# A shared ending for the last four output blocks, and the first two weight blocks computed in two halves around the last transposes of the opening

## The chip, the cores and the metric

The kernel runs as one launch on the 8 cores of one Trainium2 chip. Each core has TensorE (PE, with its weight loads as PEld), VectorE (DVE), ScalarE (ACT), GpSimd (POOL) and SyncE (SP), each with its own instruction stream, and 16 DMA engines that serve the queues of SP, ACT and POOL. The metric is the device time of the slowest core in microseconds (us). A lower time is better.

## The reference, cut to what matters

```
xn  = layernorm(x)                                  # x: (4, 4096, 1024) float32
k, v, r = xn @ Wk.T, xn @ Wv.T, sigmoid(xn @ Wr.T)
kv  = k * v
state[t+1] = decay * state[t] + kv[t]               # a scan over the 4096 tokens
wkv[t]     = state[t] + exp(time_first) * kv[t]
s   = (r * wkv) @ Wo.T
W_mix = sum over 8 ids of weights[i] * W[ids[i]]    # 8 of 32 matrices 1024 x 1024
g   = silu(xn @ W_mix.T + b_mix)
out = x + s * g
```

## The kernel before

Two cores share one of the four sequences. The core with the even number takes tokens 0 to 2559 (`FIRST`: five chunks of 512 tokens, all of them "main"). The core with the odd number takes tokens 2560 to 4095 (`SECOND`: three main chunks), and ahead of them runs five "warm" chunks over the tokens 0 to 2559, in which only k, v and the scan are computed, so that it has the state at its start. There is no exchange between cores. Both programs stand in every engine's stream: `either` (L629) branches on the parity of the core's number. The odd program stands first and is fallen into; an even core jumps over it at the start, and an odd core jumps over the even program when it has finished (the branch is L630 in the trace, the end of the block L635).

Work goes by chunk `c` and by block `eb` of 128 of the 1024 features. A **product** is eight matmuls of 128x128 weights by 512 tokens into one PSUM bank (`product`, L244). For each block PE makes pk (keys) and pv (values), and in a main chunk pr as well. ACT copies pk to `k_sb`, DVE multiplies it with pv (L394) and scans (L401). Tokens come in tiles of 128 rows; SP loads a tile, DVE takes its statistics (`stats`, L343), POOL makes scale and shift (`scale_and_shift`), ACT normalizes (`normalize`, L461, into `xn`), PE transposes (`transposes`, eight of 128x128), and ACT copies the result to `xnt` (`keep_transposed`).

**The opening** is the first chunk's four tiles: PE spins on zeros, transposes tile 0, 1, 2 and 3 with three spin matmuls behind each, and DVE copies the transposed tiles to `xnt` (ACT half of the last one, semaphore `a_head`). Then the first chunk's eight weight blocks follow (k and v columns on an odd core, k, v and r on an even one), each loaded by POOL (`load_w`, semaphore `q_w[eb]`), with the transposes of tiles 4 to 7 after blocks 4 to 7. SP asks for tiles 4 to 8 when `q_w[2]` to `q_w[6]` have landed (L540).

**The end** is the list `rest`: per output block a product of the mixed weights (`w_m`, kind "g") and, for kind "f", a product of `w_o` as well; ACT applies silu (L516), DVE multiplies and adds x (L452, L456), SP stores (L551). On an odd core `rest` has 24 entries of kind "f"; on an even core 24 of "g" and 16 of "f". The last entry's second product is made in two halves, each stored on its own (L558), and SP then waits for the stores (L563, L565) before it leaves the program.

## Time and profile before

| what | value |
|---|---|
| median of 3 runs | 405.29 us (403.68 to 405.77) |
| the profiled execution's own time | 401.45 us |
| its longest span, first to last instruction (core 3) | 399.8 us |
| PE busy on core 3 | 379.3 us (95%) |
| DVE busy on core 3 | 254.9 us (64%) |
| ACT busy on core 3 | 146.7 us (37%) |
| POOL busy on core 3 | 65.5 us (16%) |

A span is counted on each core from its own first instruction. Times in the rows are microseconds from there. A row with a `q` behind the engine's name (SPq) is the engine's sequencer: a wait, a branch or the issue of a DMA. A number in brackets at a row's end is the idle time of the engine just before the row, with what ended it.

### The profile page before, as it was taken

To read this page: it belongs to the slowest core of one execution; us is meant where nothing else is said; L and a number is where in the kernel's file an instruction comes from. 1 tells how busy PE (TensorE), PEld (TensorE's weight loads), DVE (VectorE), ACT (ScalarE), POOL (GpSimd) and SP (SyncE) were. 2 spreads that over 40 slices of the span, in tenths; PEclk is the share of its full clock that TensorE was granted. 3 is DMA by queue.
4 is the path that set the end of the run, shared out by engine and by line. 5 is a ranking of instruction groups with operands and counts; after the bars stand their busy time and mean duration, and the time that the engine had idled before them with its cause. 6 is when DMAs were issued, how large, how long until landed. Compare 5 with 4: busy or idle time off the path is not lost.

```text
span 399.8 us, 6570 instructions; the slowest of 8 cores (391.8 to 399.8 us)
## 1 busy us (share of the span) xinstructions
PE 379.3 (95%) x2012; PEld 175.0 (44%) x2012; DVE 254.9 (64%) x428; ACT 146.7 (37%) x195; POOL 65.5 (16%) x129
## 2 busy tenths in 40 slices
PE   3799889999999999999999999999999999999992
PEld 1344344444444454444444444444444444444441
DVE  3647787876876876777777787656766434444431
ACT  2413654444445445436434444332222322211120
POOL 2603332132133133122122122010000000000000
PEclk9999999999999999999999999999999999999998
DMA  6999638764564999857257419795400255455421
GB/s 203 177 195 223 206 112 176 193 113 120 155 120 126 217 202 208 178 128 161 66 116 134 70 11 198 156 234 106 87 3 0 83 157 151 145 150 157 133 80 60
DMA packets 16794, 55.13 MB, mean 138 GB/s; under 512 B 2032, under 2 KB 2288, under 8 KB 14448
## 3 DMA queue, kind: packets, MB, share of 16 engines
q0 software_dynamic: 4800, 25.17, 36.1%
q1 hardware_dynamic: 11664, 29.37, 22.9%
q8 instruction: 19, 0.31, 0.3%
q14 instruction: 23, 0.19, 0.2%
q10 hardware_dynamic: 288, 0.10, 0.1%
HBM read 73.50 MB, written 6.29 MB: 200 GB/s over the span
## 4 chain that ended last, share of the span: by engine, by line
PE 85%; DMA 8%; DVE 1%; SPq 1%; issue 1%; POOL 1%; ACT 1%; DVEq 0%; POOLq 0%; ACTq 0%
PE pv L246 35%; PE pk L246 25%; PE pk L324 10%; PE pr L246 10%; DMA xbuf<-x 3%; PE pt L240 3%; DMA w_kvr<-w 3%; PE pm L259 2%; DMA outr<-x 2%; SPq L630 1%; DVE s_st L348 1%; ACT xn L464 0%; SPq L526 0%; POOL s_rstd L576 0%; POOL s_nmr L579 0%
## 5 line engine op out<-in xcount | busy, mean ns | idle before, releaser
L246 PE MATMUL pk<-xnt,w_kvr 128*128 128x512 bf16 x512 | 121.1, 379 | 1.7 <-ACT xnt L469 1.4
L246 PE MATMUL pv<-xnt,w_kvr 128*128 128x512 bf16 x512 | 120.9, 379 | 0.0
L401 DVE TENSOR_TENSOR_SCAN y_sb<-s_dec,carry,kv_sb 128x512 f32<-128x512 f32 x64 | 82.2, 1285 | 5.5 <-DVE kv_sb L394 0.5
L394 DVE TENSOR_TENSOR kv_sb<-k_sb,pv 128x512 f32<-128x512 f32 x64 | 44.0, 688 | 51.2 <-PE pv L246 49.8
L246 PEld LDWEIGHTS pv<-xnt,w_kvr 128*128 128x128 bf16 x512 | 50.0, 98 | 60.5 <-issue 0.4
L246 PEld LDWEIGHTS pk<-xnt,w_kvr 128*128 128x128 bf16 x512 | 47.6, 98 | 59.7 <-issue 9.2
L490 ACT COPY k_sb<-pk 128x512 f32<-128x512 f32 x64 | 37.4, 585 | 61.1 <-PE pk L246 61.1
L246 PE MATMUL pr<-xnt,w_kvr 128*128 128x512 bf16 x192 | 45.4, 379 | 0.0
L324 PE MATMUL pk<-xnt,w_m 128*128 128x512 bf16 x192 | 45.4, 379 | 0.0
L246 PE MATMUL pv<-outr,w_o 128*128 128x512 bf16 (+1 forms) x192 | 44.5, 375 | 0.0
L516 ACT ACTIVATE k_sb<-pk,s_bias 128x512 f32<-128x512 f32 x24 | 16.5, 688 | 62.4 <-PE pk L324 62.4
L495 ACT ACTIVATE r_sb<-pr 128x512 bf16<-128x512 f32 x24 | 14.3, 597 | 65.8 <-PE pr L246 65.8
L469 ACT COPY xnt<-pt 128x1024 bf16<-128x1024 bf16 x28 | 28.3, 1010 | 26.8 <-PE pt L240 26.8
L573 POOL TENSOR_SCALAR s_vep<-s_mv 128x1 f32<-128x1 f32 x32 | 5.9, 186 | 168.7 <-DVE s_mv L354 168.6
L348 DVE BATCH_NORM_STATS2 s_st<-outr 128x6 f32<-128x512 f32 x40 | 25.7, 685 | 6.8 <-DMA outr<-x 6.6
L464 ACT ACTIVATE xn<-outr,s_nmr,s_rstd 128x1024 bf16<-128x1024 f32 x20 | 24.8, 1238 | 11.7 <-POOL s_nmr L579 11.7
L324 PEld LDWEIGHTS pk<-xnt,w_m 128*128 128x128 bf16 x192 | 18.8, 98 | 22.6
L246 PEld LDWEIGHTS pr<-xnt,w_kvr 128*128 128x128 bf16 x192 | 18.8, 98 | 22.7
L246 PEld LDWEIGHTS pv<-outr,w_o 128*128 128x128 bf16 x192 | 18.8, 98 | 22.0
L579 POOL TENSOR_SCALAR s_nmr<-s_mv,s_rstd 128x1 f32<-128x1 f32 x32 | 25.4, 795 | 5.6 <-POOL s_rstd L576 5.6
L452 DVE TENSOR_TENSOR kv_sb<-k_sb,pv 128x512 f32<-128x512 f32 x12 | 8.3, 688 | 21.6 <-PE pv L246 20.1
L240 PE MATMUL pt<-s_ident,xn 128*128 128x128 bf16 x232 | 18.1, 222 | 3.3 <-ACT xn L464 3.3
(54 smaller groups left out, 207.2 us busy)
## 6 DMA issues: line engine op xcount, KB each, us to landing
wst<-wsel POOLq DMA_DIRECT2D x16, 1024.0 KB, 9.6
outr<-x SPq DMA_DIRECT2D x20, 512.0 KB, 5.2
xbuf<-x SPq DMA_DIRECT2D x12, 512.0 KB, 7.9
xbuf<-xt SPq DMA_DIRECT2D x24, 256.0 KB, 3.3
w_kvr<-w POOLq DMA_DIRECT2D x8, 512.0 KB, 10.2
yt<-kv_sb SPq DMA_DIRECT2D x12, 256.0 KB, 2.3
yt<-y_sb SPq DMA_DIRECT2D x11, 256.0 KB, 2.1
w_kvr<-w POOLq DMA_DIRECT2D x2, 1024.0 KB, 17.6
```

Of the source, the lines that this page charges most:

```text
L240: tr = e.transpose(to[:, db * P:(db + 1) * P], xn[t % 2][:, db * P:(db + 1) * P], s_ident[:])
L246: mm = e.matmul(bank[:, lo:hi], weights[:, base + db * P: base + (db + 1) * P], moving[:, db * CH + lo: db * CH + hi], start=(db == 0), st ...
L324: mm = e.matmul(pk[gi % 2][:], w_m[:, db * D + ob * P: db * D + (ob + 1) * P], xnt[m][:, db * CH:(db + 1) * CH], start=(db == 0), stop=(db ...
L348: e.bn_stats(s_st[t % 2][:, 6 * h:6 * (h + 1)], row_buf[half.rows_at(t)][:, h * CH:(h + 1) * CH]).then_inc(v_stat, 1)
L394: e.tensor_tensor(out=kv_sb[n % 2][:], in0=k_sb[n % 2][:], in1=pv[n % 2][:], op=ALU.mult).then_inc(v_kv, 1)
L401: e.tensor_tensor_scan(out=y_sb[n % 2][:, 1:1 + CH], data0=s_dec[:, eb:eb + 1].broadcast_to((P, CH)), data1=kv_sb[n % 2][:], initial=carry ...
L464: e.activation(xn[t % 2][:], row_buf[half.rows_at(t)], AF.Identity, bias=s_nmr[t % 2][:], scale=s_rstd[t % 2][:]).then_inc(a_norm, 1)
L469: e.copy(transposed(half, t), pt[:].rearrange("p (d t) -> p d t", t=P)).then_inc(a_xnt, 1)
L490: e.copy(k_sb[n % 2][:], pk[n % 2][:]).then_inc(a_k, 1)
L495: e.activation(r_sb[n % 2][:], pr[n % 2][:], AF.Sigmoid).then_inc(a_r, 1)
L516: e.activation(k_sb[gi % 2][:], pk[gi % 2][:], AF.Silu, bias=s_bias[:, ob:ob + 1]).then_inc(a_silu, 1)
L579: e.tensor_scalar(out=s_nmr[t % 2][:], in0=s_mv[t % 2][:, 0:1], scalar1=s_rstd[t % 2][:], scalar2=-1.0, op0=ALU.mult, op1=ALU.mult).then_i ...
```

## The change

The first two weight blocks' k and v products are each made in two halves of 256 tokens. The first half of the tokens (tiles 0 and 1) is multiplied between the transposes, the second half after them; the spin matmuls behind tiles 1, 2 and 3 are gone. To that end DVE copies tile 0 ahead of the statistics of tile 3, the last tile's second half goes to the bank `pt`, and an odd core asks for tiles 4 to 8 at `q_w[0, 1, 2, 3, 5]` (even cores as before).

The last four entries of `rest` are now the blocks 4 to 7 of the last main chunk on both kinds of core, with the same buffers, columns (`cols`) and semaphores of their own, so that DVE's and SP's part of them is one piece of code behind the branch (`vector_ending`, `sync_ending`). An odd core's DVE and SP jump over the even program ahead of these four entries. PE and ACT keep theirs inside the branch. On even cores the order of `rest` changes from eight times g f g g f to twelve times g f g and four f.

```
+FIRST = Half(0, 5, 2, 6, [2, 3, 4, 5, 6], list(range(12, 38, 2)) + [44, 52, 60], [], [28, 32],
+SECOND = Half(5, 3, 3, 2, [0, 1, 2, 3, 5],
...
-        for t in range(TPC):
-            transposes(t, head_bank[t], head_bank[t] if t < TPC - 1 else last_head_bank)
-            mm = spin(3)
-        mm.then_inc(t_warm, 1)
+        rows = xnt[half.xnt_slot(0)]
+        transposes(0, head_bank[0], head_bank[0])
+        spin(3).then_inc(t_warm, 1)
+        transposes(1, head_bank[1], head_bank[1])
+        e.wait_ge(v_xnt, 2)
+        e.wait_ge(q_w[0], 16)
+        product(pk[0], w_kvr, 0, rows, 0, HC)
+        transposes(2, head_bank[2], head_bank[2])
+        product(pv[0], w_kvr, D, rows, 0, HC)
+        e.wait_ge(q_w[1], 16)
+        product(pk[1], w_kvr, W_EB, rows, 0, HC)
+        transposes(3, head_bank[3], last_head_bank)
+        product(pv[1], w_kvr, W_EB + D, rows, 0, HC)
+        e.wait_ge(a_head, 1)
+        e.wait_ge(v_xnt, TPC)
+        product(pk[0], w_kvr, 0, rows, HC, CH).then_inc(t_k, 1)
+        product(pv[0], w_kvr, D, rows, HC, CH).then_inc(t_v, 1)
+        product(pk[1], w_kvr, W_EB, rows, HC, CH).then_inc(t_k, 1)
+        product(pv[1], w_kvr, W_EB + D, rows, HC, CH).then_inc(t_v, 1)
...
+        stats(0)
+        stats(1)
+        stats(2)
+        keep_first(0)
+        stats(3)
+        for t in range(1, TPC):
+            keep_first(t)
...
             elif before is None:
-                e.wait_ge(q_w[t - 2], 16)
+                e.wait_ge(q_w[half.x_after[t - TPC]], 16)
...
         @block.vector
         def _(e):
             either(e, vector_program)
+            vector_ending(e)
...
             load_rows(e, 0, 0)
             either(e, sync_program)
+            sync_ending(e)
```

PE's order in the opening of an odd core, in which pk0, pv0, pk1 and pv1 are the banks of the first two weight blocks, pt, pm, pr0 and pr1 take transposes, and wst0 is the spin's zeros. Before:

```order
L240 MATMUL pm<-s_ident,xn1 128x128 x7
L230 MATMUL pk0<-wst0 128x512 x3
L240 MATMUL pr0<-s_ident,xn0 128x128 [waits a_norm]
L240 MATMUL pr0<-s_ident,xn0 128x128 x7
L230 MATMUL pk0<-wst0 128x512 x3
L240 MATMUL pr1<-s_ident,xn1 128x128 [waits a_norm]
L240 MATMUL pr1<-s_ident,xn1 128x128 x3
L240 MATMUL pv0<-s_ident,xn1 128x128 x4
L230 MATMUL pk0<-wst0 128x512 x3
L246 MATMUL pk0<-xnt3,w_kvr 128x512 [waits a_head,v_xnt,q_w0]
L246 MATMUL pk0<-xnt3,w_kvr 128x512 x7
L246 MATMUL pv0<-xnt3,w_kvr 128x512 x8
```

And now:

```order
L259 MATMUL pm<-s_ident,xn1 128x128 x7
L265 MATMUL pk0<-xnt3,w_kvr 128x256 [waits v_xnt,q_w0]
L265 MATMUL pk0<-xnt3,w_kvr 128x256 x7
L259 MATMUL pr0<-s_ident,xn0 128x128 [waits a_norm]
L259 MATMUL pr0<-s_ident,xn0 128x128 x7
L265 MATMUL pv0<-xnt3,w_kvr 128x256 x8
L265 MATMUL pk1<-xnt3,w_kvr 128x256 [waits q_w1]
L265 MATMUL pk1<-xnt3,w_kvr 128x256 x7
L259 MATMUL pr1<-s_ident,xn1 128x128 [waits a_norm,v_xnt]
L259 MATMUL pr1<-s_ident,xn1 128x128 x3
L259 MATMUL pt<-s_ident,xn1 128x128 x4
L265 MATMUL pv1<-xnt3,w_kvr 128x256 x8
```

The waits for the first two weight blocks, which stood behind all transposes, now stand ahead of those of tiles 2 and 3; even cores run the same order.

SP's loads of the tiles 1 to 8 on an odd core. Before:

```order
L526 DMA outr2<-x 128x1024
L526 DMA outr3<-x 128x1024 x2
L526 DMA outr4<-x 128x1024 [waits q_w2]
L526 DMA outr4<-x 128x1024 [waits q_w3]
L526 DMA xbuf0<-x 128x1024 [waits q_w4]
L526 DMA xbuf1<-x 128x1024 [waits q_w5]
L526 DMA xbuf2<-x 128x1024 [waits q_w6]
```

And now:

```order
L584 DMA outr2<-x 128x1024
L584 DMA outr3<-x 128x1024 x2
L584 DMA outr4<-x 128x1024 [waits q_w0]
L584 DMA outr4<-x 128x1024 [waits q_w1]
L584 DMA xbuf0<-x 128x1024 [waits q_w2]
L584 DMA xbuf1<-x 128x1024 [waits q_w3]
L584 DMA xbuf2<-x 128x1024 [waits q_w5]
```

Each of the tiles 4 to 7 is asked for two weight blocks earlier, tile 8 one earlier.

DVE's last rows in the odd program and its branch out of it (the rows behind the branch belong to the even program). Before:

```order
L452 TENSOR_TENSOR y_sb0<-k_sb0,pv0 128x512 [waits a_silu,q_out2,t_s]
L456 TENSOR_TENSOR y_sb0<-y_sb0,xbuf2 128x512 [waits v_sg,q_xt4]
L435 TENSOR_TENSOR y_sb1<-k_sb1,pv1 128x256 [waits a_silu,q_out3,q_xt5,t_s]
L440 TENSOR_TENSOR y_sb1<-y_sb1,xbuf2 128x256 [waits v_sg]
L435 TENSOR_TENSOR y_sb1<-k_sb1,pr0 128x256 [waits t_s]
L440 TENSOR_TENSOR y_sb1<-y_sb1,xbuf2 128x256 [waits v_sg]
L630 UNCONDITIONAL_BRANCH
```

And now:

```order
L484 TENSOR_TENSOR kv_sb1<-kv_sb1,xbuf1 128x512 [waits v_sg,q_xt3]
L480 TENSOR_TENSOR y_sb0<-k_sb0,pv0 128x512 [waits a_silu,q_out2,t_s]
L484 TENSOR_TENSOR y_sb0<-y_sb0,xbuf2 128x512 [waits v_sg,q_xt4]
L480 TENSOR_TENSOR y_sb1<-k_sb1,pv1 128x512 [waits a_silu,q_out3,t_s]
L484 TENSOR_TENSOR y_sb1<-y_sb1,xbuf2 128x512 [waits v_sg,q_xt5]
L698 UNCONDITIONAL_BRANCH
```

The branch now stands behind the twentieth entry instead of the last one; SP's branch has moved in the same way, to ahead of its last stores.

## Rows read from the trace of the kernel before

**Rows 1.** Spans and mean granted TensorE clock of three cores.

```profile
core 3: 399.8 us, clock 0.996
...
core 6: 393.3 us, clock 0.991
core 7: 398.8 us, clock 0.993
```

**Rows 2.** Timeline of core 3 at its end: start, duration, engine, line, operation.

```profile
392.38 1.19 SPq L558 DMA_DIRECT2D yt<-y_sb  x2
```

**Rows 3.** Sequencer rows by line, core 3: duration ns min/median/max, first and last start.

```profile
L565 SPq EVENT_SEMAPHORE  x2: 17/17/17, 394.1 to 396.8; - x2
...
L630 DVEq COMPARE_BRANCH  x2: 50/54/57, 3.8 to 392.8; - x2
L630 SPq COMPARE_BRANCH  x2: 43/46/49, 4.2 to 396.8; - x2
...
L635 DVEq DRAIN  x1: 22/22/22, 395.6 to 395.6; - x1
L635 SPq DRAIN  x1: 9/9/9, 399.6 to 399.6; - x1
```

**Rows 4.** The same view of the even core 6.

```profile
L565 SPq EVENT_SEMAPHORE  x2: 17/17/17, 392.1 to 393.0; - x2
...
L635 SPq DRAIN  x1: 7/7/7, 393.1 to 393.1; - x1
```

**Rows 5.** Timeline of DVE on core 3 in the last entries.

```profile
381.68 0.69 DVE L452 TENSOR_TENSOR kv_sb<-k_sb,pv 128x512 f32<-128x512 f32 x1 [1.90 <-PE pv L246]
...
385.13 0.69 DVE L452 TENSOR_TENSOR kv_sb<-k_sb,pv 128x512 f32<-128x512 f32 x1 [1.90 <-PE pv L246]
```

**Rows 6.** Timeline of PE on core 3, opening to second chunk.

```profile
13.05 1.01 PE L240 MATMUL pm<-s_ident,xn 128*128 128x128 bf16 x8 [0.52 <-ACT xn L464]
...
19.15 1.89 PE L246 MATMUL pk<-xnt,w_kvr 128*128 128x512 bf16 x8 [0.39 <-ACT xnt L478]
...
47.05 0.61 PE L240 MATMUL pt<-s_ident,xn 128*128 128x128 bf16 x8 [1.38 <-ACT xn L464]
...
50.95 0.61 PE L240 MATMUL pt<-s_ident,xn 128*128 128x128 bf16 x8
52.91 1.89 PE L246 MATMUL pk<-xnt,w_kvr 128*128 128x512 bf16 x8 [1.35 <-ACT xnt L469]
```

**Rows 7.** Core 3: SP's issues of tiles 4 and 8, tile 8's landing, DMA share.

```profile
21.00 0.33 SPq L526 DMA_DIRECT2D outr<-x  x1
...
37.74 0.33 SPq L526 DMA_DIRECT2D xbuf<-x  x1
...
xbuf<-x SPq DMA_DIRECT2D x1, 512.0 KB, 6.6
...
21.00:44.30 23.30, 22.39 (x116) 10.28 (x114) 14.24 (x23) 7.79 (x10) 3.89 (x9) 1.00 1.02 231
```

**Rows 8.** Timeline of PE on core 6 in its opening.

```profile
16.71 1.01 PE L240 MATMUL pt<-s_ident,xn 128*128 128x128 bf16 x8 [4.54 <-ACT xn L464]
...
22.88 0.39 PE L240 MATMUL pv<-s_ident,xn 128*128 128x128 bf16 x4
...
24.30 1.89 PE L246 MATMUL pk<-xnt,w_kvr 128*128 128x512 bf16 x8 [0.39 <-ACT xnt L478]
```

**Rows 9.** Core 6: POOL's issues of two weight blocks, each one's time to landing.

```profile
13.16 0.66 POOL L592 DMA_DIRECT2D w_kvr<-w  x1 [5.88 <-issue]
...
15.40 0.62 POOL L592 DMA_DIRECT2D w_kvr<-w  x1 [0.17 <-issue]
...
w_kvr<-w POOLq DMA_DIRECT2D x1, 768.0 KB, 8.1
...
w_kvr<-w POOLq DMA_DIRECT2D x1, 768.0 KB, 11.1
```

**Rows 10.** Core 6 by stretch: PE, PEld, DVE, ACT, POOL busy, granted clock, DMA.

```profile
15.30:22.00 6.70, 5.29 (x31) 3.18 (x32) 3.04 (x6) 4.57 (x4) 5.07 (x13) 0.50 0.99 163
```

More of the change, by code:

```diff
@@ L38, with __init__ @@
 class Half:
-    def __init__(self, n_warm, n_main, lead, ring_from, mix_slots, wr_slots, wo_slots, ahead, rest):
+    def __init__(self, n_warm, n_main, lead, ring_from, x_after, mix_slots, wr_slots, wo_slots, ahead, rest):
         self.n_warm = n_warm
@@ L53, in __init__, with cols, xt_at @@
         self.ahead = ahead
-        self.rest = rest
+        self.rest = rest + [("f", n_main - 1, ob) for ob in range(NB - N_END, NB)]
+        self.n_rest = len(rest)
+    def cols(self, m):
+        return (m + MAX_MAIN - self.n_main) * CH
+    def xt_at(self, gi):
+        return (gi - self.n_rest) % 6
     def xnt_slot(self, c):
@@ L176, in build_program @@
     q_out = [sem(f"q_out{i}") for i in range(4)]
+    q_pre = [sem(f"q_pre{i}") for i in range(N_END)]
+    q_xt_end = [sem(f"q_xt_end{i}") for i in range(N_END)]
+    q_end = [sem(f"q_end{i}") for i in range(N_END - 1)]
     q_last = [sem(f"q_last{i}") for i in range(2)]
@@ L357, in vector_program, with keep_first @@
         e.memset(carry[:], 0.0).then_inc(v_zero, 1)
-        for t in range(TPC):
-            stats(t)
-        for t in range(TPC):
+        def keep_first(t):
             e.wait_ge(t_tr, t + 1)
@@ L426, in vector_program @@
         si = len(half.ahead)
-        for gi, (kind, m, ob) in enumerate(half.rest):
+        for gi, (kind, m, ob) in enumerate(half.rest[:half.n_rest]):
             e.wait_ge(a_silu, gi + 1)
@@ L454, in vector_program, with vector_ending @@
             e.wait_ge(v_sg, gi + 1)
-            e.wait_ge(q_xt[gi % 6], 16 * (gi // 6 + 1))
+            e.wait_ge(q_xt[half.xt_at(gi)], 16 * (gi // 6 + 1))
             e.tensor_tensor(out=out_sb[gi % 4], in0=out_sb[gi % 4],
-                            in1=xt_sb[gi % 6], op=ALU.add).then_inc(v_y, 1)
+                            in1=xt_sb[half.xt_at(gi)], op=ALU.add).then_inc(v_y, 1)
+    def vector_ending(e):
+        for j in range(N_END - 1):
+            e.wait_ge(a_end, j + 1)
+            e.wait_ge(q_pre[j], 16)
+            e.wait_ge(t_end, j + 1)
+            e.tensor_tensor(out=out_sb[j], in0=k_sb[j % 2][:], in1=pv[j % 2][:],
+                            op=ALU.mult).then_inc(v_sg_end, 1)
+            e.wait_ge(v_sg_end, j + 1)
+            e.wait_ge(q_xt_end[j], 16)
+            e.tensor_tensor(out=out_sb[j], in0=out_sb[j], in1=xt_sb[j],
+                            op=ALU.add).then_inc(v_y_end, 1)
+        j = N_END - 1
+        e.wait_ge(a_end, j + 1)
+        e.wait_ge(q_pre[j], 16)
+        e.wait_ge(q_xt_end[j], 16)
+        for i, bank in enumerate((pv[j % 2], pr[0])):
+            e.wait_ge(t_end, j + i + 1)
+            e.tensor_tensor(out=out_sb[j][:, i * HC:(i + 1) * HC],
+                            in0=k_sb[j % 2][:, i * HC:(i + 1) * HC],
+                            in1=bank[:, i * HC:(i + 1) * HC],
+                            op=ALU.mult).then_inc(v_sg_end, 1)
+            e.wait_ge(v_sg_end, j + i + 1)
+            e.tensor_tensor(out=out_sb[j][:, i * HC:(i + 1) * HC],
+                            in0=out_sb[j][:, i * HC:(i + 1) * HC],
+                            in1=xt_sb[j][:, i * HC:(i + 1) * HC],
+                            op=ALU.add).then_inc(v_y_end, 1)
     def scalar_program(e, half):
```

110 lines of the change are left out of this document (58 added, 52 removed).

## The prediction, made before the changed kernel ran

> **What bounds the kernel now.** I read the spans of all cores first, then the end of the slowest core, then PE's timeline in the opening, and last the DMA queues there. All four odd cores take 398.8 to 399.8 us, all four even ones 391.8 to 393.3; the page is of core 3, the slowest, and core 6 is the slowest even one [rows 1]. So two bounds stand 6.5 us apart: an odd core can lose at most that much before an even one decides, and what an even core loses counts only beyond it. Between opening and end PE is never idle for more than about 0.1 us at a time on either kind of core, so what is won or lost in the opening is carried to the end unchanged. What remains to be read is the two ends of each program.
>
> The end of an odd core: its last two stores are issued at 392.4 and 0.85 us later [rows 2]. SP's last wait is over at 396.8, and then SP needs until 399.6 from its branch to the DRAIN behind the block [rows 3]. On core 6 the same step, which falls through, takes 0.1 us, from 393.0 to 393.1 [rows 4]. DVE pays the same for its own branch, 392.8 to 395.6 [rows 3], but nobody waits for it.
>
> The opening of an odd core: the first product starts at 19.15, the second chunk at 52.91. The sixteen products and four sets of transposes between would take about 29.5 us; PE waits for tile 6's normalized rows (1.38 of idle at 47.05), shorter at tiles 4 and 5, and for the copy of tile 7 at the chunk's end (1.35) [rows 6]. Behind that stand the DMA engines: from 21.0 to 44.3 their mean busy share reads 1.02, which is full [rows 7].
>
> **The change, part by part.**
>
> *The exit of an odd core.* SP's branch moves ahead of the last stores. The 2.7 us between its branch and the DRAIN [rows 3] become the 0.1 us of a core that falls through [rows 4]: **-2.6 us**. What hides the moved branches: SP has nothing queued behind its own but the next store, a step of 3.45 us later (distance of two rows of DVE) [rows 5]. DVE works 1.55 us of each step and idles 1.90 [rows 5]; a branch of 2.8 us makes its entry 21 about 0.5 to 0.9 us late. Queued behind it are only DVE's own last entries; who waits is PE, which overwrites that pv two entries later, 5.2 us after the first one was ready, and ACT with `k_sb`. The multiply takes 0.69, so the cover is 4.5 us, and DVE catches up 1.9 us per step. Without that cover PE would wait for the rest. Even at twice the branch's price (5.6) PE would wait for nothing, so I take zero. PE's own branch stays where it is, and so should the landing of the last store, 3.6 us after its issue (393.2 to 396.8); the store before it took 1.7 (392.4 to 394.1) [rows 2, 3], so up to 1.9 more could be won there on an odd core.
>
> *The opening of an odd core.* Four half products move ahead of 19.15, at best 4 x 0.86 = 3.45 us. But the first needs tile 1 copied (about 15.1, when weight block 0 has landed as well), and by then PE has been idle since 13.9, where it spun before. At 13.05 eight transposes take 1.01 us, at 47.05 0.61 [rows 6]: at the first PE was still at 1.2 GHz, at the second at 2.4. Before, the spin brought it up; if now it stays low until 18 to 21 (an estimate), the third weight block starts at 24.7 to 26.2 instead of 26.05 (19.15 + 4 x 1.73): a gain between 1.4 and nothing. At full clock from the start it would be 2.5. So the half products are worth little here.
>
> The earlier loads of x decide instead. Tile 4 is asked for when block 2 has landed (21.00), tile 8 when block 6 has (37.74): beside tiles of x the weight blocks land 4.2 us apart [rows 7]. The engines are full until 44.3, when tile 8 lands (37.74 + 6.6) [rows 7]. The order of the transfers changes, their sum doesn't: tile 6 is asked for two blocks earlier and lands some 8 us earlier, so the wait at 47.05 goes; the weights behind it land later, and the last to land is no longer tile 8 but weight block 7, at about the same 44.3. What is late next is weight block 7: its two products (3.45) and the step from tile 7's transposes to the second chunk, 50.95 to 52.91 = 1.96 [rows 6], give 44.4 + 3.45 + 1.96 = 49.8. PE's own sum with the low clock gives 26.2 + 6 x 3.45 + 3 x 0.44 + 1.96 = 50.2. I take 50.2 against 52.91: **-2.7 us**. Bounds: 49.0 (-3.9), if block 7 lands one us earlier and the clock rises early, to 52.9 (0), if it lands 3 us later. The other odd cores are built alike and lie within 1 us [rows 1], so all four come to about 399.8 - 2.6 - 2.7 = **394.5**.
>
> *The opening of an even core.* Here weight blocks land later, as each has a third more: on core 6 block 0 at 13.16 + 8.1 = 21.3, block 1 at 15.40 + 11.1 = 26.5 [rows 9]. Before, the first product started at 24.30 and block 1 was asked for 5.2 us later, so its landing cost nothing. Now PE waits for block 1 **ahead of** tile 3's transposes. From 26.5: half product 0.9, transposes of tile 3 0.6, copy and semaphores 1.0 (22.88 + 0.39 to 24.30) [rows 8], four half products 3.45, and the two pr products, which stay whole behind them, 3.45: the third block starts at 35.9 or 36.0. Before it was 24.30 + 6 x 1.73 = 34.7. So an even core **loses 1.3 us**. The other even cores have the same sum and shorter spans. I add 0.3 for a part of the first half products at the low clock. Bounds of this term: +1.0 (block 1 half a us earlier) to +4.7 (below). Core 6: 393.3 + 1.6 = **394.9**.
>
> *At nothing:* the columns of xt and yt, the new semaphores, SP's nine waits instead of six (0.05 each, while the last store flies), tile 0's copy ahead of tile 3's statistics (0.6 us of DVE in a wait for tile 3's load; on an even core it may wait for tile 0's transposes, but the wait for block 1 covers that), and the order of `rest` on an even core: PE's work is the same, a g takes 1.73 and DVE 1.55.
>
> *The sum.* Odd cores 394.5, even ones 394.9: the even ones become the slowest, 4.9 us under 399.8. The profiled execution took 401.45, 1.65 more than its span; with the same margin it would be 396.5. The median of the runs shown is 405.29, so I forecast 405.29 - 4.9 = **400.4 us**.
>
> **The rivals.**
>
> *1. The low clock lasts longer on even cores.* On core 6 PE spun until 12.2, idled for 4.54 us [rows 8], and from 15.3 to 22.0 the granted clock reads 0.50 [rows 10], that is 1.2 GHz. The new wait for block 1 is 1 to 3 us of idle, and the spins between the transposes are gone. The price: a stretch like that one (6.7 us) costs half its length, 3.4 us on top of 1.3: 393.3 + 4.7 = 398.0, -1.8, **403.5**. Against it: the new gap is shorter than that one. The Trainium skill says the same of the cause (TensorE: Matmul & The Clock Gate, Part 1): "the default state is throttled, and activity releases the throttle". By that rule the spins taken out would be paid for here; core 6's row agrees that an idle PE falls back.
>
> *2. One of the two gains on odd cores is missing:* the weights come so much later that the second chunk starts at 52.9 as before, or the exit costs the same because another branch or fetch takes its place. Either leaves -2.6 or -2.7: **402.6**. For the first speaks that the engines are full; for the second, that DVE's and SP's new position behind the branch has not been run.
>
> *3. Even cores lose nothing* because block 1 lands in time, and odd cores gain both: the slowest is core 6 at 393.3, -6.5, **398.8**. The landing times [rows 9] speak against it.
>
> *4. Slower.* An even core holds 1.2 GHz through the opening and into the first chunk, since PE is kept waiting there for weights. It decides as soon as an even core loses more than 6.5 us, that is 1.3 and half of a low stretch of over 10.4 us; to be over 0.5% slower it takes 14.5 us of it. With 16 us: 393.3 + 9.3 = 402.6, +2.8, **408.1**. Against it: behind block 1 the weights are ahead of PE on even cores, and the low stretch that I have a row for is 6.7 us long [rows 10].
>
> *5. The change doesn't do what it says:* both gains fail, **405** within a us.
>
> **How the numbers follow.** Forecast (-4.2 to -5.8) 0.55; rival 1 0.15, of which half lands within 0.5% (2.0 us, about what a measurement of this kernel can tell from no change); rival 2 0.14; rival 3 0.07; rival 4 0.05; rival 5 0.04. Faster: 0.55 + 0.08 + 0.14 + 0.07 = 0.84; same 0.07 + 0.04 = 0.11; slower 0.05. The range holds the forecast, rivals 2 and 3 and the better half of rival 1: from 398.4, rival 3's time and a little of the runs' own spread, to 403.2.
>
> **What would show it.** In the new profile an odd core's SP should go from its last wait to the DRAIN in 0.1 us, with a branch of about 2.7 us on SP and DVE near 370 and no idle of PE behind it. The odd cores' second chunk should start near 50, with PE waiting for weights ahead of blocks 5 or 7 and no longer for tile 6. On even cores PE should stand idle ahead of pk1's first half, and the first full block should start 1 to 2 us later than before. Odd and even spans should lie within 1 us of each other. The forecast is wrong if even cores still lie several us under the odd ones (then block 1's wait costs less), or if the granted clock of an even core reads 0.5 beyond 30 us.

## The result, and the profile after

The changed kernel took 398.88 us (median of 4 runs, 398.44 to 400.45) against 404.49 us for the kernel before on the same chip (4 runs, 402.87 to 405.77). The ratio is 0.9883, with a 95% interval of 0.9851 to 0.9914: faster, by 4.7 us going by the ratio. Run again on another chip (e5 below), it took 398.29 us against 402.81, ratio 0.9889 (0.9871 to 0.9907). The forecast was a step of 4.9 us. Two executions of before and one of e1 took 35 to 76 us longer, with the cores of one die at a lower clock, and are left out of every figure.

The profiled execution of the changed kernel took 398.44 us. Its spans, to set beside [rows 1] (a core and its span, then its mean granted clock):

```profile
core 1: 396.7 us, clock 0.981
...
core 3: 395.0 us, clock 0.997
core 4: 396.8 us, clock 0.995
...
core 7: 396.7 us, clock 0.985
```

The 6.5 us between odd and even cores are gone, and an even core, 4, is the slowest, with two odd cores 0.1 us behind it. Each run lists all eight spans, so the two kinds can be followed over all runs: on the second chip the median odd span went from 400.3 to 395.1 us and the median even one from 392.9 to 395.1. The time is the longest of the eight spans and 1.65 us; that longest span was an odd core's in all 11 runs of before, and in 3 of 6 runs of the changed kernel.

**The exit of an odd core**, to set beside [rows 3]. Sequencer rows by line on core 3 (duration in ns, first and last start in us); L633 is SP's wait for the last two stores, L698 the branches, L703 the end of the block:

```profile
L698 DVEq COMPARE_BRANCH  x2: 50/54/57, 3.3 to 377.2; - x2
...
L698 SPq COMPARE_BRANCH  x2: 43/46/49, 4.5 to 378.3; - x2
...
L633 SPq EVENT_SEMAPHORE  x2: 17/17/17, 392.4 to 394.8; - x2
...
L703 SPq DRAIN  x1: 7/7/7, 394.8 to 394.8; - x1
```

SP's last wait and its DRAIN read the same 394.8; in [rows 3] they stood at 396.8 and 399.6. Both branches stand near 378 now. What they cover is seen in the timelines of DVE and of PE there (start, duration; in brackets the idle time ahead of the row and what ended it):

```profile
377.16 0.69 DVE L484 TENSOR_TENSOR y_sb<-y_sb,xbuf 128x512 f32<-128x512 f32 x1 [0.17 <-DVE y_sb L480]
380.59 0.69 DVE L492 TENSOR_TENSOR kv_sb<-k_sb,pv 128x512 f32<-128x512 f32 x1 [2.73 <-PE pv L265]
...
383.20 0.69 DVE L492 TENSOR_TENSOR kv_sb<-k_sb,pv 128x512 f32<-128x512 f32 x1 [1.07 <-PE pv L265]
```

```profile
377.75 1.89 PE L265 MATMUL pv<-outr,w_o 128*128 128x512 bf16 x8
379.48 1.89 PE L356 MATMUL pk<-xnt,w_m 128*128 128x512 bf16 x8
381.21 1.89 PE L265 MATMUL pv<-outr,w_o 128*128 128x512 bf16 x8
```

DVE's idle time ahead of entry 21 is 2.73 instead of the 1.90 of [rows 5], so it comes 0.83 us late, makes it good in the next step (1.07), and PE's rows have no idle time at all.

**The opening of an odd core.** PE on core 3, to set beside [rows 6]:

```profile
12.74 1.01 PE L259 MATMUL pm<-s_ident,xn 128*128 128x128 bf16 x8 [1.13 <-ACT xn L519]
17.04 1.86 PE L265 MATMUL pk<-xnt,w_kvr 128*128 128x256 bf16 x8 [3.29 <-DVE xnt L397]
...
26.97 1.89 PE L265 MATMUL pk<-xnt,w_kvr 128*128 128x512 bf16 x8
...
49.03 0.61 PE L259 MATMUL pt<-s_ident,xn 128*128 128x128 bf16 x8
50.99 1.24 PE L265 MATMUL pk<-xnt,w_kvr 128*128 128x512 bf16 x5 [1.35 <-ACT xnt L524]
```

The wait for tile 6 is gone and the second chunk starts at 50.99 instead of 52.91. But PE waits for no later weight block here: it waits 3.29 us for DVE's copy of tile 1 ahead of the first half product, and the third block starts at 26.97, later than the 26.05 of before. DVE on core 3 shows why:

```profile
11.96 0.67 DVE L397 COPY xnt<-pt 128x1024 bf16<-128x1024 bf16 x1
14.54 1.28 DVE L384 BATCH_NORM_STATS2 s_st<-outr 128x6 f32<-128x512 f32 x2 [1.92 <-DMA outr<-x]
...
16.12 0.67 DVE L397 COPY xnt<-pm 128x1024 bf16<-128x1024 bf16 x1
```

Tile 1's transposes are done by 13.8, but its copy stands in DVE's order behind the statistics of tile 3, and these wait for tile 3's rows, which landed at 14.38. Core 5, where they landed at 12.43, shows more of what the forecast had in mind:

```profile
15.41 1.03 PE L265 MATMUL pk<-xnt,w_kvr 128*128 128x256 bf16 x8 [1.93 <-DVE xnt L397]
...
23.51 1.89 PE L265 MATMUL pk<-xnt,w_kvr 128*128 128x512 bf16 x8
...
31.58 1.89 PE L265 MATMUL pk<-xnt,w_kvr 128*128 128x512 bf16 x8 [0.56 <-DMA w_kvr<-w]
...
36.89 1.89 PE L265 MATMUL pk<-xnt,w_kvr 128*128 128x512 bf16 x8 [1.25 <-DMA w_kvr<-w]
...
50.16 1.89 PE L265 MATMUL pk<-xnt,w_kvr 128*128 128x512 bf16 x8 [1.35 <-ACT xnt L524]
```

Here weights hold PE ahead of blocks 4 and 5 (0.56 and 1.25 us), not of block 7, and the second chunk starts at 50.16. On cores 1 and 7 the third block started at 27.70 and 28.75 and the second chunk at 52.69 and 52.78, no better than before (52.14 and 51.89).

**The opening of an even core.** PE on core 6, to set beside [rows 8]:

```profile
21.17 1.87 PE L265 MATMUL pk<-xnt,w_kvr 128*128 128x256 bf16 x8 [1.29 <-DMA w_kvr<-w]
...
26.48 1.03 PE L265 MATMUL pk<-xnt,w_kvr 128*128 128x256 bf16 x8 [0.97 <-DMA w_kvr<-w]
...
35.83 1.89 PE L265 MATMUL pk<-xnt,w_kvr 128*128 128x512 bf16 x8
```

The second and third rows are the half product of block 1 behind its wait and the third block, 35.83 against 34.7 before (24.30 + 6 x 1.73 in [rows 8]). On core 4 the same three places (the second row is the first second-half product), and then the stretch behind the wait by its granted clock, in the columns of [rows 10]:

```profile
27.36 1.59 PE L265 MATMUL pk<-xnt,w_kvr 128*128 128x256 bf16 x8 [2.60 <-DMA w_kvr<-w]
...
31.21 1.04 PE L265 MATMUL pk<-xnt,w_kvr 128*128 128x256 bf16 x8
...
38.16 1.89 PE L265 MATMUL pk<-xnt,w_kvr 128*128 128x512 bf16 x8
```

```profile
20.85:27.68 6.83, 2.84 (x29) 2.26 (x28) 1.49 (x4) 2.48 (x2) 3.74 (x8) 1.00 1.02 151
27.68:31.09 3.41, 3.41 (x22) 2.62 (x20) 1.17 (x11) 0.79 (x2) 0.00 (x0) 0.50 0.98 142
```

After 2.60 us of idle the granted clock fell to 0.50 (1.2 GHz) for 3.41 us. From block 1's landing (27.23) to the third block core 4 takes 10.93 us, core 6 9.49; in the trace of before the same distance was 8.0 to 8.2 on the four even cores, so the wait by itself costs 1.3 to 1.5 us.

### The profile page after: what moved, and what is told of

Read it like the earlier page. It is cut to its first block, busy times and chain, and to the rows that moved or that the text cites. A ratio compares the mean times of both kernels' runs of the same rounds, so it can differ in the third digit from the quotient of the medians.

```text
span 396.7 us, 6621 instructions; the slowest of 8 cores (394.3 to 396.8 us)
## 1 busy us (share of the span) xinstructions
PE 377.7 (95%) x2035; PEld 178.3 (45%) x2035; DVE 254.8 (64%) x428; ACT 146.3 (37%) x195; POOL 65.7 (17%) x129
## 4 chain that ended last, share of the span: by engine, by line
PE 93%; DMA 3%; SPq 1%; DVE 1%; issue 0%; ACT 0%; DVEq 0%; ACTq 0%
PE pv L265 38%; PE pk L265 29%; PE pk L356 10%; PE pr L265 10%; PE pt L259 3%; DMA outr<-x 3%; PE pm L278 2%; SPq L698 1%; DVE s_st L384 0%; SPq L584 0%; PE pr L259 0%; ACT xnt L524 0%; DVE y_sb L504 0%; ACT k_sb L573 0%; DVE xnt L397 0%
## 5 line engine op out<-in xcount | busy, mean ns | idle before, releaser
L265 PE MATMUL pk<-xnt,w_kvr 128*128 128x512 bf16 (+1 forms) x528 | 122.4, 375 | 6.2 <-DVE xnt L397 4.8
L265 PE MATMUL pv<-xnt,w_kvr 128*128 128x512 bf16 (+1 forms) x528 | 122.2, 375 | 0.0
L265 PEld LDWEIGHTS pv<-xnt,w_kvr 128*128 128x128 bf16 x528 | 52.0, 99 | 59.2
L265 PEld LDWEIGHTS pk<-xnt,w_kvr 128*128 128x128 bf16 x528 | 49.5, 99 | 63.0 <-issue 13.6
L436 DVE TENSOR_TENSOR kv_sb<-k_sb,pv 128x512 f32<-128x512 f32 x64 | 44.0, 687 | 49.3 <-PE pv L265 47.9
L265 PE MATMUL pr<-xnt,w_kvr 128*128 128x512 bf16 x192 | 45.4, 379 | 0.0
L356 PE MATMUL pk<-xnt,w_m 128*128 128x512 bf16 x192 | 45.4, 379 | 0.0
L550 ACT ACTIVATE r_sb<-pr 128x512 bf16<-128x512 f32 x24 | 14.3, 597 | 65.8 <-PE pr L265 65.8
L647 POOL TENSOR_SCALAR s_nmr<-s_mv,s_rstd 128x1 f32<-128x1 f32 x32 | 25.6, 801 | 5.6 <-POOL s_rstd L644 5.6
L259 PEld LDWEIGHTS pt<-s_ident,xn 128*128 128x128 bf16 x236 | 15.6, 98 | 8.2 <-issue 1.6
L460 DVE TENSOR_TENSOR outr<-kv_sb,r_sb 128x512 bf16<-128x512 f32 x24 | 16.6, 692 | 4.1 <-DVE kv_sb L454 4.1
```

The lines of the kernel that those rows point to most:

```text
L259: tr = e.transpose(to[:, db * P:(db + 1) * P], xn[t % 2][:, db * P:(db + 1) * P], s_ident[:])
L265: mm = e.matmul(bank[:, lo:hi], weights[:, base + db * P: base + (db + 1) * P], moving[:, db * CH + lo: db * CH + hi], start=(db == 0), st ...
L356: mm = e.matmul(pk[gi % 2][:], w_m[:, db * D + ob * P: db * D + (ob + 1) * P], xnt[m][:, db * CH:(db + 1) * CH], start=(db == 0), stop=(db ...
L436: e.tensor_tensor(out=kv_sb[n % 2][:], in0=k_sb[n % 2][:], in1=pv[n % 2][:], op=ALU.mult).then_inc(v_kv, 1)
L460: e.tensor_tensor(out=outr[m][:, eb * CH:(eb + 1) * CH], in0=kv_sb[n % 2][:], in1=r_sb[n % 2][:], op=ALU.mult).then_inc(v_outr, 1)
L647: e.tensor_scalar(out=s_nmr[t % 2][:], in0=s_mv[t % 2][:, 0:1], scalar1=s_rstd[t % 2][:], scalar2=-1.0, op0=ALU.mult, op1=ALU.mult).then_i ...
```

## The experiments

All ran beside the kernel before on the same chip. Odd and even are the medians of the four spans of that kind over the runs of a kernel (4 to 8 each, 10 to 12 of before), in us.

| kernel | ratio to before (95%) | odd | even |
|---|---|---|---|
| before (beside each group) | 1 | 400.0 to 400.3 | 392.4 to 392.9 |
| e1: ending alone | 0.994 (0.992 to 0.9961) | 397.1 | 393.3 |
| e2: ending, earlier x | 0.9927 (0.9909 to 0.9945) | 395.8 | 392.4 |
| e3: ending, half products | 0.9936 (0.9916 to 0.9957) | 397.4 | 394.9 |
| e5: the changed kernel (all three) | 0.9889 (0.9871 to 0.9907) | 395.1 | 395.1 |
| e4: changed, tile 1 copied first | 0.99 (0.988 to 0.992) | 395.1 | 395.8 |
| e7: even cores, block 1 whole | 0.9893 (0.9877 to 0.9908) | 395.6 | 393.9 |
| e8: even cores, spins in the wait | 0.9913 (0.9898 to 0.9927) | 395.1 | 395.8 |
| e6: e4 with the old opening on even cores | 0.9864 (0.985 to 0.9878) | 395.0 | 392.8 |
| e10: e6 with more spins on odd cores | 0.9864 (0.9843 to 0.9885) | 394.4 | 392.9 |
| e12: e10 with more spins on even cores | 0.9866 (0.9836 to 0.9896) | 394.9 | 393.3 |
| e11: branches behind the last store | 0.9932 (0.9912 to 0.9952) | 397.0 | 394.4 |

**e1, e2, e3: the parts of the change on odd cores.** e1 takes the whole new opening out of the changed kernel, e2 only the half products, e3 only the earlier loads of x. In e1 and e2, on PE and DVE (e1 also has the second piece, which is all of e3):

```
-        product(pk[0], w_kvr, 0, rows, 0, HC)
-        transposes(2, head_bank[2], head_bank[2])
...
+        for t in range(TPC):
+            transposes(t, head_bank[t], head_bank[t] if t < TPC - 1 else last_head_bank)
+            mm = spin(3)
+        mm.then_inc(t_warm, 1)
...
-        stats(2)
-        keep_first(0)
-        stats(3)
+        for t in range(TPC):
+            stats(t)
```

```
-SECOND = Half(5, 3, 3, 2, [0, 1, 2, 3, 5],
+SECOND = Half(5, 3, 3, 2, [2, 3, 4, 5, 6],
```

> The shared ending alone: the opening of the kernel before (whole products behind all four sets of transposes, spins between them, DVE's old order, x asked for behind weight blocks 2 to 6 on both kinds of core). Theory A (the prediction): the exit of an odd core is worth 2.6 us and nothing else moves, so odd spans fall from about 399.3 to 396.7, even ones stay near 392.5, the time falls by 2.6 us (ratio 0.9935). Theory B (the branch is only paid elsewhere: DVE's late entry 21 makes PE wait, or the branch's fetch holds up a store): odd spans stay above 398 and PE shows an idle time of 1 us or more near 378.

> The shared ending and the earlier loads of x on odd cores, with the old opening on PE and DVE (no half products). Theory A (the prediction): the x loads alone are worth 2.7 us on an odd core, the second chunk there starts at 50.2 instead of 52.9, odd spans come to 394.1, even cores keep 392.5, so this kernel is as fast as the changed one or up to 2 us faster: 5.0 to 5.5 us under before (ratio 0.987), 0 to 2 us under the changed kernel. Theory B (the half products carry the gain on odd cores, since the wait for tile 6 would have been short anyway): the second chunk starts at 52 or later, the time is 2 us or more above the changed kernel (ratio to before 0.992 or more).

> The changed kernel, but odd cores ask for x behind weight blocks 2 to 6 as before; the half products and the shared ending stay. Theory A: the wait for tile 6 ahead of its transposes returns on odd cores, their second chunk starts at 52.5 to 53.5, odd spans come to 396.7 to 397.5 on the median; even cores read as in the changed kernel (394.3 to 396.8); the time is 1 to 2 us above the changed kernel (ratio to before 0.991). Theory B (the half products give the odd cores their gain): second chunk near 50 to 51, the same time as the changed kernel.

Measured: e1 is 2.4 us faster than before by its ratio, with odd spans 3.1 us shorter and even ones 0.4 longer: theory A, the exit is worth what the profile said. e2 reads like its theory B (second chunk at 51.8 or later, 0.9927), as if the half products carried the gain, and e3 in its odd spans like its theory A (397.4), as if the earlier loads did. Each of the two edits of the opening, put on e1, is worth next to nothing in time (0.994 to 0.9927 and to 0.9936), while both together give 0.9889. In odd spans: the earlier loads alone -1.3, the half products alone +0.3, both -2.0 (e5, on another chip, where before read 0.2 us more). PE's rows say why. First e2, core 3: tile 3's transposes, and the second chunk.

```profile
19.59 0.59 PE L257 MATMUL pr<-s_ident,xn 128*128 128x128 bf16 x4 [1.40 <-ACT xn L503]
...
53.34 1.89 PE L263 MATMUL pk<-xnt,w_kvr 128*128 128x512 bf16 x8 [1.35 <-ACT xnt L508]
```

Then e3, core 3: the first half product, tile 6's transposes and the second chunk.

```profile
15.39 1.03 PE L265 MATMUL pk<-xnt,w_kvr 128*128 128x256 bf16 x8 [1.52 <-DVE xnt L397]
...
47.61 0.61 PE L259 MATMUL pt<-s_ident,xn 128*128 128x128 bf16 x8 [1.38 <-ACT xn L519]
...
53.47 1.89 PE L265 MATMUL pk<-xnt,w_kvr 128*128 128x512 bf16 x8 [1.35 <-ACT xnt L524]
```

In e2 nothing holds PE behind the opening any more, but the opening itself ends late: tile 3's rows landed at 13.5 to 16.3 on the four odd cores, the third block started at 27.7 to 31.4, and the second chunk follows 24.0 us behind it on every one of them. In e3 the third block starts early (23.54 on core 3), and tiles 4 to 7 hold PE as before: the wait for tile 6 reads 1.38, the value of [rows 6]. So there are two bounds, one behind the other. The old x loads hold the second chunk near 52 or later (51.6 at the earliest in any trace with them); PE's own chain holds it at 24.0 us behind the third block. Each edit lifts one of them.

**e4: DVE's order.**

```
         keep_first(0)
+        keep_first(1)
         stats(3)
-        for t in range(1, TPC):
+        for t in range(2, TPC):
             keep_first(t)
```

> The changed kernel, but DVE copies tile 1 as well as tile 0 ahead of the statistics of tile 3. In the changed kernel's trace the copy of tile 1 stood behind these statistics, which waited for tile 3's load (to 14.38 on core 3), and the first half product started at 17.04 instead of the 15.1 of the prediction. Theory A (that place in DVE's order cost it): tile 1 is copied near 14, the first half product of an odd core starts at 15.1 to 15.6, as soon as weight block 0 has landed, and the third block starts 1 to 1.5 us earlier where PE's clock stays low, at 25.5 to 26.5; odd spans fall by up to 1 us, even ones stay, so the time moves by 0 to -1 us. Theory B (PE waits for the weights and the clock, whatever DVE does): third block and spans as in the changed kernel.

On core 3 DVE copies tile 1 at 13.65, though tile 3 landed as late as in the changed kernel (14.5), and PE's first half product now waits for weight block 0 and for nothing else:

```profile
13.65 0.69 DVE L397 COPY xnt<-pm 128x1024 bf16<-128x1024 bf16 x1 [1.49 <-PE pm L259]
```

```profile
15.28 1.86 PE L265 MATMUL pk<-xnt,w_kvr 128*128 128x256 bf16 x8 [1.73 <-DMA w_kvr<-w]
```

The first half product starts at 15.1 to 16.2 on the four odd cores (15.5 to 18.1 in e5), the third block at 24.7 to 26.3 (26.2 to 27.8 in e5), the second chunk at 49.8 to 51.5 (50.4 to 51.9). Theory A holds for the place in DVE's order, but the median odd span doesn't move (395.1). Nor could the time show a gain: the edit stands in the even program too, even spans read 395.8 (394.9 in e3 on the same chip), and the longest span was an even core's in all 6 runs. In its trace the third block came 10.9 us behind block 1 on three even cores and 10.2 on the fourth; whether DVE's order there has a part in that is not shown.

**e5 to e8: the even cores.** e5 is the changed kernel again. e6 gives even cores their old opening (and odd ones e4's order). e7 leaves the halves of block 0 on even cores, makes block 1 whole, and puts its wait behind tile 3's transposes; e8 fills the wait for block 1 with spins. The core of each edit, in this order (`half.wr_at` is empty on even cores):

```
+        if half.wr_at:
...
+        else:
+            for t in range(TPC):
+                transposes(t, head_bank[t], head_bank[t] if t < TPC - 1 else last_head_bank)
+                mm = spin(3)
```

```
-        e.wait_ge(q_w[1], 16)
-        product(pk[1], w_kvr, W_EB, rows, 0, HC)
+        if half.wr_at:
+            e.wait_ge(q_w[1], 16)
+            product(pk[1], w_kvr, W_EB, rows, 0, HC)
         transposes(3, head_bank[3], last_head_bank)
...
+        lo = HC if half.wr_at else 0
+        e.wait_ge(q_w[1], 16)
+        product(pk[1], w_kvr, W_EB, rows, lo, CH).then_inc(t_k, 1)
```

```
         product(pv[0], w_kvr, D, rows, 0, HC)
+        if not half.wr_at:
+            spin(10, 1)
         e.wait_ge(q_w[1], 16)
```

> The changed kernel as it is, for runs on the same chip as the others of this call. Both theories: ratio to before 0.988 (0.985 to 0.991); median span of odd cores 395.1, of even cores 394.6; the slowest core is an odd one in about half of the runs. On an even core whose clock is at full speed the third block starts 9.5 us behind the landing of weight block 1, and 10.9 us where the granted clock falls to half after that wait.

> Odd cores: the changed kernel with DVE's copy of tile 1 ahead of the statistics of tile 3. Even cores: the opening of the kernel before, with whole products behind all transposes and the spins between them. Theory A (the half products cost even cores 1.7 to 2 us, because PE waits for block 1 ahead of tile 3's transposes, and give odd cores 0.7 and more only together with the earlier x): even spans go back to a median of 392.5 to 393, odd ones stay at a median of 395, the slowest core is an odd one in nearly all runs, the mean of the longest span is 395.8, so the time is about 1 to 1.5 us under the changed kernel (ratio to before 0.985). Theory B (even cores have become slower from something else in the change, the new order of their last entries or the columns): even spans stay at 394.5 or more and the time stays as in the changed kernel.

> The changed kernel, but on even cores only the first weight block is made in halves; tile 3's transposes come ahead of the wait for block 1, and block 1's products are whole, behind block 0. Odd cores unchanged. Theory A (the place of the wait for block 1): the third block of an even core starts about 7.0 us behind block 1's landing at most (two whole products and the two pr products, 4 times 1.73) instead of 9.5, which is 33 to 34.5 here; even spans come to 392.5 to 393.5; the time falls by up to 0.5 us only, since odd cores then decide (mean of the longest span 397). Theory B (the spins that were taken out: PE idles and its clock falls): even cores keep a stretch at half clock behind the wait, their third block starts 36 or later and the spans stay at 394.5 or more.

> The changed kernel, with ten spin matmuls on even cores ahead of their wait for block 1 (into the bank that block 1's first product opens anyway), so that PE is busy there instead of idle. Theory B (rival 1 of the prediction, the clock falls in that wait): no even core shows half clock behind the landing of block 1, the third block starts 9.5 us behind it on all four; even spans fall by up to 1.4 us on the cores that would have fallen back, by 0.5 on the median. Theory A: the third block stands 9.5 us behind block 1 on nearly all cores with or without the spins, and even spans stay at a median of 394.6; the spins cost nothing.

e5 came as expected: the third block started 9.5 and 9.6 us behind block 1 on cores 4 and 2, and 10.9 on cores 0 and 6, whose granted clock fell behind the wait (to 0.50 from 26.0 to 29.4, and 25.6 to 29.1). In the four traces with this opening on even cores (the changed kernel, e3, e5, e11) six of sixteen cores fell back in this way, at 10.9 us, and the other ten took 9.5 to 9.6. e6 bears out theory A: even spans go back to 392.8, which is before's value, so neither the order of their last entries nor the columns cost anything, and the half products cost an even core 2.3 us. The time is 397.45 us (397.33 to 397.6) against 398.29 of e5 on the same chip.

In e7 even spans lie between (393.9). Core 4, the half product of block 0 behind the wait for its weights, its second half, and the third block:

```profile
21.44 1.03 PE L265 MATMUL pk<-xnt,w_kvr 128*128 128x256 bf16 x8 [1.89 <-DMA w_kvr<-w]
...
25.17 1.03 PE L265 MATMUL pk<-xnt,w_kvr 128*128 128x256 bf16 x8 [0.93 <-ACT xnt L537]
...
33.82 1.89 PE L265 MATMUL pk<-xnt,w_kvr 128*128 128x512 bf16 x8
```

The wait for block 1 (landed at 26.5) is gone, and the third block starts 12.5 us behind block 0's landing (21.3), where e5 took 14.6 to 16.3, and the kernel before 12.8 to 14.7 over its two traces (that of the prediction and e9). So far theory A. But on cores 2 and 6 the granted clock stayed at 0.50 until 25.9 and 26.1, and there it took 14.1 and 14.4: theory B has a share too, and the clock of the half products is that share.

In e8 no even core fell to half clock behind its wait, as theory B expected, and yet even spans grew to 395.8 and the ratio is no better than e5's (0.9913 against 0.9889, with ranges that overlap a little), which no theory expected. Core 4, whose block 1 landed at 25.8:

```profile
25.18 2.81 PE L247 MATMUL pk<-wst 128*128 128x512 bf16 x10
27.83 1.04 PE L265 MATMUL pk<-xnt,w_kvr 128*128 128x256 bf16 x8
```

The ten spins run until 27.8 and PE comes to block 1 two us after its landing (0.7 to 2.1 on the four even cores): where they run on like this, they cost more than the clock would have. The price of the clock by itself is read from e5, 10.9 against 9.5, 1.4 us on the cores that fall.

**e9: the kernel before, once more**, unchanged.

> The kernel before, once more, for its opening on another execution. In the profile that the prediction read, tile 3's rows landed at 11.8 to 12.5 on all four odd cores, the third block started at 25.3 to 26.3 and the second chunk at 51.9 to 53.0; in the traces of the later runs tile 3 landed anywhere from 11.5 to 16.3. Theory C (that profile was an early one; the landing of tile 3 scatters from run to run whatever the opening): here tile 3 lands behind 13.5 on at least two odd cores, their third block starts at 27 or later, and their second chunk 24.0 behind it or later. Theory D (the change itself makes tile 3 land later): it lands at 11.5 to 12.6 on all four again.

402.01 us. Tile 3 landed at 12.1, 13.1, 12.4 and 11.1, the third block started at 25.9, 27.3, 26.0 and 24.9, the second chunk at 53.6, 52.1, 51.8 and 52.5. Theory C falls in its numbers, and D is not shown either. Over the traces of the other kernels there are two kinds of start: where tile 0's rows land at 4.6 to 4.9 after a core's first instruction, tile 3's land at 11.9 to 16.3 (28 odd cores, all but two of them behind 13.5); where they land at 5.4 or later, at 11.5 to 14.8 (20 odd cores). All eight odd cores of the two traces of before are of the second kind. Why is open. Against the change as its cause stands e1, which shares before's opening: two of its odd cores were of the first kind, and its odd spans came down by no less than the exit is worth.

**e10, e12: spins against the low clock.**

```
             transposes(0, head_bank[0], head_bank[0])
-            spin(3).then_inc(t_warm, 1)
+            spin(6).then_inc(t_warm, 1)
             transposes(1, head_bank[1], head_bank[1])
+            spin(4)
```

```
-        spin(8)
+        spin(8 if half.wr_at else 20)
```

> The kernel with the old opening on even cores and tile 1 copied ahead of tile 3's statistics on odd ones, and in addition six spin matmuls instead of three behind tile 0's transposes and four behind tile 1's on odd cores, so that PE is not idle ahead of the first half product. Theory E (the half products gain little on odd cores because PE runs them at half clock): the granted clock rises earlier, near 15 instead of 18 to 22, the third block starts at 23.5 to 25 instead of 25.4 to 26.6, the second chunk of all odd cores starts at 49.8 to 50.3, where weight block 7 holds it; odd spans fall to a median of 394.3, and the time falls by up to 0.6 us. Theory F (the low clock no longer matters, weight block 7 decides): second chunk and odd spans as without the spins (50.5 to 51.2, median 395.0).

> The kernel with the old opening on even cores and tile 1 first and more spins on odd ones, and now twenty spin matmuls instead of eight ahead of tile 0's transposes on even cores, where PE stood idle for 5.8 us (12.5 to 18.6 on core 0) and the granted clock was at half from 16.2 to 23.0 on that core, 15.8 to 19.2 and 15.9 to 22.7 on two others. Theory B (the low clock behind PE's idle time costs even cores): no even core falls to half clock before 25, its first product starts up to 1 us earlier behind weight block 0, even spans fall from a median of 392.9 to 392.3 and the mean of the longest even span from 395.2 to 394.6; the time falls by 0.3 us or less, since the odd cores' longest span is 395.2 on the mean too. Theory A (even cores are late because weight block 0 lands late, from 20 to 24 in the traces): even spans stay as they are.

In e10 PE on core 3 has no idle time to speak of ahead of the first half product, which now runs at full clock (1.03 us instead of 1.86); weights hold it at block 4 (the forecast had blocks 5 or 7), and the second chunk starts at 49.57:

```profile
15.09 1.03 PE L265 MATMUL pk<-xnt,w_kvr 128*128 128x256 bf16 x8 [0.19 <-DVE xnt L408]
...
24.68 1.89 PE L265 MATMUL pk<-xnt,w_kvr 128*128 128x512 bf16 x8
...
32.29 1.89 PE L265 MATMUL pk<-xnt,w_kvr 128*128 128x512 bf16 x8 [0.54 <-DMA w_kvr<-w]
```

Second chunks start at 49.6 to 50.5 on the four odd cores (50.5 to 51.2 in e6), and odd spans read 394.4 against 395.0: in PE's rows this is theory E. In the spans it isn't settled: e12 has the same odd program, ran on e6's chip, and reads 394.9 there, with second chunks at 50.3 to 51.2. The time is 397.07 us, the lowest median of all, but the ratio is e6's, since even cores decide half of its runs. In e12 one even core of four shows half clock ahead of its first product, where three did in e10, and even spans stayed as they were (393.3): theory A of its two. e6, e10 and e12 cannot be told apart; all three lie about 0.25% under the changed kernel, e6 with a range that meets e5's only at its lower end.

**e11: what the last store of an odd core waits for.** Against the changed kernel, at the end of PE's and of ACT's program:

```
+        if half.wr_at:
+            e.wait_ge(q_last[1], 16)
```

> The changed kernel, but on odd cores PE and ACT wait for the landing of the last store ahead of their branch out of the odd program. In the changed kernel that branch is taken while the last store is on its way: a transfer of 16 KB of instructions starts 0.6 us behind the store's issue, lasts 1.47 us, and the store lands 3.4 us after its issue (1.7 on even cores, which have no such branch). Theory G (the instructions fetched behind the branch hold up the store): here the last store of an odd core lands 1.7 us after its issue, and the branch then costs 3 to 4 us behind it, so odd spans grow by 1.5 to 2 us. Theory H (an odd core's last store takes 3.4 us for another reason): it still lands 3.4 us after its issue, and odd spans grow by 3 to 4 us.

On core 3, SP's issue of the last two stores (start of the first, and the time to the end of the second), and sequencer rows: L637 is SP's wait for them, L702 and L707 are the branch and the end of the block:

```profile
390.08 1.22 SPq L629 DMA_DIRECT2D yt<-y_sb  x2
```

```profile
L637 SPq EVENT_SEMAPHORE  x2: 17/17/17, 392.1 to 392.7; - x2
...
L702 PEldq COMPARE_BRANCH  x2: 93/1726/3359, 4.2 to 392.9; - x2
...
L707 SPq DRAIN  x1: 7/7/7, 392.8 to 392.8; - x1
...
L707 PEldq DRAIN  x1: 38/38/38, 396.3 to 396.3; - x1
```

The last store is issued at 390.97 and has landed at 392.7, 1.8 us later, where it took 3.4 in the changed kernel (391.34 to 394.8). Behind it PE's branch takes 3.36 us, and odd spans grow by 1.9: theory G. What delays an odd core's last store comes with PE's and ACT's leaving the odd program. It is not PE's branch itself, as the expectation had it: in the changed kernel that is over at 391.3, when the store is issued (ACT's DRAIN stands at 391.6). Core 3 of the changed kernel:

```profile
L698 PEldq COMPARE_BRANCH  x2: 93/1806/3519, 4.3 to 387.7; - x2
...
L703 PEldq DRAIN  x1: 32/32/32, 391.3 to 391.3; - x1
```

What runs beside the store is a further transfer of instructions (last section). The Trainium skill states why such a branch takes long (Runtime: NRT & Kernel Launch, Instruction fetch mechanics): a taken branch whose target isn't held "forces a DMA fetch of the target page before execution can continue". The trace agrees, with 3.36 us for PE's.

## Why the prediction came out as it did, step by step

**The exit of an odd core: right, and shown.** Forecast -2.6 us; e1 alone gave -2.4 by its ratio (1.6 to 3.2) and -3.1 in the median odd span. The moved branches cost nothing: DVE was 0.83 us late (forecast 0.5 to 0.9) and PE never waited. The landing of the last store stayed slow as forecast (3.4 us behind its issue, 3.6 before), and e11 shows that it is PE's and ACT's leaving that slows it.

**The opening of an odd core: the attribution failed.** The step was "the half products are worth little here" and "The earlier loads of x decide instead", at -2.7 us. Measured: -1.3 for the loads alone, +0.3 for the half products alone, -2.0 for both, and in time hardly anything but for both. The forecast put the third block's start at 24.7 to 26.2 with the half products and read 26.05 without them, so that only the transfers were left to decide. That start is what the half products are for: where tile 3 lands late it was 27.7 to 31.4 without them (e2) and 24.7 to 26.3 with them (e4, tile 3 at 14.3 to 15.6). In the changed kernel it was 23.5 to 28.8, and where it is later than about 26 PE's own chain of 24.0 us gives the second chunk, not weight block 7. Where it was early the number was right, 50.16 on core 5 and 49.6 to 50.5 in e10 against 50.2, but not its path: block 7 landed at 44.3 to 45.4, near the 44.3 of the forecast, and PE never waited for it; the weights that held PE were those of blocks 3 to 5.

Two things made it late. The first half product was forecast for "about 15.1". The prediction put DVE's new order at nothing and spoke of tile 0's copy only; it was tile 1's copy, left behind the statistics of tile 3, that cost 17.04 - 15.28 = 1.8 us between core 3 of the changed kernel and of e4. And the opening was read from one execution, in which tile 3's rows landed at 11.8 to 12.5 on all four odd cores; later traces of kernels with the same loads ahead of tile 3 have it at up to 16.3. The low clock of the half products was forecast, and the sum had counted it; without it the third block starts at 24.2 to 25.3 (e10, e12) instead of 25.4 to 26.6 (e6), and odd spans are 0.6 us shorter in e10 and 0.1 in e12.

**The opening of an even core: right in kind, low in size.** Forecast +1.6, of which 1.3 for the wait and 0.3 for the clock; measured +2.2 (392.9 to 395.1), and 2.3 given back in e6. The chain behind block 1 was right: forecast from 26.5 to 35.9, which is 9.4 us, measured 9.5. The wait by itself, 1.3 to 1.5, fits as well. The term that was mis-sized is the clock's, put at 0.3 for the first half products alone: six of sixteen even cores fell back to 1.2 GHz behind the new wait, at 1.4 us each, which is 0.5 us on the mean, and since the slowest core decides, it counts for more than its mean. The rest of the 0.6 us isn't assigned. It is rival 1 on a smaller scale: a stretch of 3.4 us instead of 6.7. The rule of the Trainium skill that was cited there (TensorE: Matmul & The Clock Gate, Part 1: activity releases the throttle) agrees with core 4's and e5's rows; e8 shows that it doesn't make spins worth their own time. One premise was misread without effect on the sum, which goes by landing times: a weight block of an even core holds half more than one of an odd core, not a third (768 KB in [rows 9], 512 KB on core 3).

**At nothing.** The order of the last entries on even cores, the columns and the waits: nothing, by e6 and e1.

**The sum: right, in part by luck.** Odd cores gained some 0.7 us less from the opening than forecast and 0.5 more from the exit; that the two misses offset each other (5.2 us in all against 5.3) was nothing the prediction foresaw. Even cores lost 0.6 more. In the median spans, 394.5 and 394.9 were forecast and 395.1 and 395.1 measured, so the tie was right, and the step in time, 4.7 and 4.5 us by the two ratios, is 0.2 to 0.4 us short of 4.9. The time itself, 398.88, stands next to rival 3's 398.8 and 1.5 us under the forecast's 400.4, but rival 3 isn't what happened: even cores did lose, and its step was 6.5 us. Half of the 1.5 is the base, 405.29 then and 404.49 with a fourth run. What the prediction didn't reckon with is scatter: with odd and even cores level, the longest of the eight spans in e5 (398.29 - 1.69 = 396.6) lies 1.5 us above the medians of both kinds, and a gain of some tenths on the median core of one kind no longer shows in the ratio.

Of what would show it: SP's exit, the even cores' wait and the level spans came as written; the branches came near 378 instead of 370. PE waited for weights on core 5 alone, and there ahead of blocks 3, 4 and 5. The first full block of an even core came 1.1 to 1.2 us later on cores 6 and 0, as written, and 4.0 and 4.9 later on cores 2 and 4, where block 0 had also landed 2.1 to 2.6 us later than before.

## What to carry to other kernels

Where two waits stand one behind the other on one engine, cost the two edits that remove them together and each alone: here each alone was worth about 0.5 us or less and both together 2 us. An operation that is moved ahead of a wait on an in-order engine helps only if everything that its consumer needs is moved with it: look for the next instruction of the same kind that was left behind. And once the kinds of cores are level, the longest of all cores decides, so a bound that is read from one execution should be set beside others, to see how far its transfers scatter.
